# Graph stage written out, the elu sum moved from GpSimd to VectorE, ranks by five matmuls

## The edit

Four edits, in one diff. The graph stage is written out in full: `PEEL1` becomes the number of groups, so the loop of `slots` is empty, and no `hold` needs its dummy. POOL no longer sums: in its place it subtracts 1 from the rows of `xb` in place (`minus_one`, group t-2, behind the two `power` steps). DVE drops the in-place `ex` step and sums `min(exp, 1) + rr` itself (`d_x2`, behind `d_probs`). The ranks come from one matmul over all 40 columns of `hot` (which has a fifth, zero block) and four over shifted blocks; the fifth block of the result is the count.

```diff
-    with eng.Fori(peeled // RING, (peeled + looped) // RING) as k:
-        for j in range(RING):
-            emit(Group(k * RING + j, j))
+    if looped:
+        with eng.Fori(peeled // RING, (peeled + looped) // RING) as k:
+            for j in range(RING):
+                emit(Group(k * RING + j, j))
...
-    DEPTH1, PEEL1 = 7, 12
+    DEPTH1, PEEL1 = 7, NG
...
-        hot = sb("hot", [P, 2, TPG, NE], BF16)
+        hot = sb("hot", [P, 2, TPG + 1, NE], BF16)
...
+            nc.gpsimd.memset(hot[:], 0.0).then_inc(consts, 1)
...
-            def add(t):
-                g = back(t, 4, NG)
-                if g is None:
-                    return
-                after(pool, S["elu_pos"], g)
-                after(pool, S["elu_neg"], g)
-
-                plain(pool, landed(sent[g.two], g, TPG, RING))
-                nc.gpsimd.tensor_tensor(rowb[:, g.ring, :, 0:C], ex[:, g.two], rr[:, g.two],
-                                        ALU.add).then_inc(S["x2_ok"], 1)
+            def minus_one(t):
+
+                g = back(t, 2, NG)
+                if g is None:
+                    return
+                hold(pool, of(S["fn_ok"], g))
+                nc.gpsimd.tensor_scalar(xb[:, g.ring], xb[:, g.ring], 1.0, -1.0, ALU.mult,
+                                        ALU.add).then_inc(S["xm1_ok"], 1)
...
             def slot(t):
-                add(t)
                 send(t, range(TPG))
...
                       lambda g: rstd[:, g.two], "rstd_ok", "fn_ok")
+                minus_one(t)
                 number(t)
...
-                for b in range(TPG):
-                    nc.tensor.matmul(ps_rank[:, b, :], before[:], hot[:, g.two, b, :], start=True, stop=(b == 0))
-                    for a in range(b):
-                        nc.tensor.matmul(ps_rank[:, b, :], ones_bf[:], hot[:, g.two, a, :], start=False,
-                                         stop=(a == b - 1))
-                for b in range(TPG):
-                    m = nc.tensor.matmul(ps_tot, ones_bf[:], hot[:, g.two, b, :], start=(b == 0), stop=(b == TPG - 1))
+                nc.tensor.matmul(ps_rank, before[:], hot[:, g.two], start=True, stop=False)
+                for k in range(1, TPG + 1):
+                    m = nc.tensor.matmul(ps_rank[:, k:TPG + 1, :], ones_bf[:], hot[:, g.two, 0:TPG + 1 - k, :],
+                                         start=False, stop=(k == TPG))
...
+                after(dve, S["xm1_ok"], g)
                 V.scalar_tensor_tensor(rr[:, g.two], bank(B_H), 0.0, xb[:, g.ring], ALU.max,
                                        ALU.add).then_inc(S["elu_pos"], 1)
-                V.tensor_scalar(ex[:, g.two], ex[:, g.two], 1.0, -1.0, ALU.min, ALU.add).then_inc(S["elu_neg"], 1)
+
+            def d_x2(t):
+
+                g = back(t, 4, NG)
+                if g is None:
+                    return
+                after(dve, S["elu_pos"], g)
+                plain(dve, landed(sent[g.two], g, TPG, RING))
+                V.scalar_tensor_tensor(rowb[:, g.ring, :, 0:C], ex[:, g.two], 1.0, rr[:, g.two], ALU.min,
+                                       ALU.add).then_inc(S["x2_ok"], 1)
...
                 d_probs(t)
+                d_x2(t)
                 d_v(t)
```

More of the change, by code:

```diff
@@ L204, in build @@
         ps_gate = ps[:, B_TR, :].rearrange("p (t h e) -> p t e h", t=TPG, e=QUAD)[:, :, 0:NE, :]
-        ps_rank = ps[:, B_SM, 128:128 + TPG * NE].rearrange("p (t e) -> p t e", e=NE)
-        ps_tot = ps[:, B_SM, 192:192 + NE]
+        ps_rank = ps[:, B_SM, 128:128 + (TPG + 1) * NE].rearrange("p (t e) -> p t e", e=NE)
         def bank(b):
@@ L219, in build @@
                  "lg_ps", "relu_ok", "mask_ok", "leaky_ok", "nmax_ok", "probs", "rsum_ok", "probs_n", "pT_ps", "pT_ok",
-                 "hout_ps", "expm", "elu_neg", "elu_pos", "x2_ok", "bn_ok", "bn2_ok",
+                 "hout_ps", "expm", "xm1_ok", "elu_pos", "x2_ok", "bn_ok", "bn2_ok",
                  "stats2", "var_eps2", "rstd2_ok", "xn_ok", "xT_ps", "xT_ok", "xlo_ok", "hid_ps", "hid_ok",
@@ L295, in load_weights @@
                 if n == 1:
-                    sp.wait_ge(consts, 23)
+                    sp.wait_ge(consts, 24)
                     for dst, src in ((w1g[:], g_w1), (w1f[:], f_w1), (b1f[:], f_b1.rearrange("(h p) -> p h", p=P)),
@@ L364, in _ @@
             nc.gpsimd.memset(wg[:], 0.0).then_inc(consts, 1)
-            pool.wait_ge(consts, 13)
+            nc.gpsimd.memset(hot[:], 0.0).then_inc(consts, 1)
+            pool.wait_ge(consts, 14)
             nc.gpsimd.affine_select(out=far[:], in_=far[:], compare_op=ALU.not_equal, fill=NEG / SLOPE, base=0,
@@ L380, in _ @@
             nc.gpsimd.tensor_copy(tok[:], tok_i[:]).then_inc(consts, 1)
-            pool.wait_ge(consts, 23)
+            pool.wait_ge(consts, 24)
             pool.dma_start(rows[NE * REGION:NE * REGION + P, :], padrow[:]).then_inc(pad0_sent, 16)
@@ L466, in _ @@
             nc.tensor.transpose(ps[:, 0, P:2 * P], a12_sb[:], ident[:]).then_inc(setup_pe, 1)
-            pe.wait_ge(consts, 23)
+            pe.wait_ge(consts, 24)
             pe.wait_ge(setup_dve, 2)
@@ L1054, in d_gate @@
                     after(dve, S["rank_ps"], g, 2)
-                    V.tensor_tensor(hot[:, g.two], hit[:, g.two], wide(hmx[:, g.two]),
+                    V.tensor_tensor(hot[:, g.two, 0:TPG], hit[:, g.two], wide(hmx[:, g.two]),
                                     ALU.is_equal).then_inc(S["hot_ok"], 1)
@@ L1077, in d_route @@
                     after(dve, S["carried"], g, 1)
-                    V.tensor_tensor(pos[:, g.two], ps_rank, carry[:].unsqueeze(1).to_broadcast([P, TPG, NE]),
+                    V.tensor_tensor(pos[:, g.two], ps_rank[:, 0:TPG, :], carry[:].unsqueeze(1).to_broadcast([P, TPG, NE]),
                                     ALU.add).then_inc(S["pos_ok"], 1)
@@ L1081, in d_route @@
                     after(dve, S["pos_ok"], g)
-                    V.tensor_tensor(carry[:], ps_tot, carry[:], ALU.add).then_inc(S["carried"], 1)
-                    V.tensor_tensor(pos2[:, g.two], pos[:, g.two], hot[:, g.two], ALU.mult).then_inc(S["pos_hot"], 1)
+                    V.tensor_tensor(carry[:], ps_rank[:, TPG, :], carry[:], ALU.add).then_inc(S["carried"], 1)
+                    V.tensor_tensor(pos2[:, g.two], pos[:, g.two], hot[:, g.two, 0:TPG], ALU.mult).then_inc(S["pos_hot"], 1)
                 if k == 2:
```

## What the kernel has to compute

```python
h = feat @ W                                   # feat = layernorm(x)
logits = (h @ a_1).T + h @ a_2 + (h @ a_12) @ h.T
e = where(adj > 0, leaky_relu(logits, 0.2), -9e15)
h_out = feat @ W_1 + (softmax(e) @ feat) @ W_2
x = x + elu(h_out)
...
H = gelu(xn @ W1 + b1)                         # xn = layernorm(x)
probs = softmax(H @ Wg + bg); assign = argmax(probs)
x = x + probs[assign] * (H @ Wd[assign] + bd[assign])
```

## Baseline

| | |
|---|---|
| median of three runs | 723.3 us (721.51 to 723.45) |
| the profiled execution | 726.1 us |
| its span on the core | 724.3 us |
| busy in the span | PE 86%, DVE 71%, ACT 64%, POOL 63%, weight loads 70% |
| granted TensorE clock, mean of the span | 0.96 of full speed |
| from the first sum (line 402) to the last | 33.9 to 427.4 us, 32 of them |
| expert stage | from about 466 us to the end |

### One profiled run, no edit

One profiled execution on the slowest core, in us unless ns is written; L12 is line 12 of the kernel. 1 busy time (PEld: TensorE's weight loads), 2 busy tenths in 40 slices (PEclk: granted clock), 3 DMA queues, 4 the chain that ended last, 5 costly groups with the idle time before them and its releaser, 6 DMA issues. The chain is left out here.

```text
span 724.3 us, 18298 instructions
## 1 busy us (share of the span) xinstructions
PE 620.6 (86%) x4458; PEld 509.7 (70%) x4459; DVE 514.5 (71%) x2173; ACT 466.3 (64%) x972; POOL 452.9 (63%) x692
## 2 busy tenths in 40 slices
PE   3789989898898898898888875089999999999994
PEld 2667777676676667676666653079889898888993
DVE  4689999898888889789888854446564655555561
ACT  1569989888788897798888963153535444353540
POOL 5134767777777777777777664306656565655566
PEclk9999999999999999999999997589999999999997
DMA  4522121121211212112111000313222232223220
GB/s 135 155 64 64 57 77 57 57 75 49 76 56 44 80 52 69 59 48 73 59 44 53 24 30 26 91 27 81 75 75 74 73 81 67 78 70 79 70 64 28
DMA packets 66302, 47.33 MB, mean 65 GB/s; under 512 B 9143, under 2 KB 60855, under 8 KB 66258
## 3 DMA queue, kind: packets, MB, share of 16 engines
q1 hardware_dynamic: 56626, 29.15, 15.1%
q0 software_dynamic: 8480, 17.13, 7.4%
q10 hardware_dynamic: 1152, 0.54, 0.3%
HBM read 29.13 MB, written 18.17 MB: 65 GB/s over the span
## 5 line engine op out<-in xcount | busy, mean ns | idle before, releaser
L841 ACT ACTIVATE hT<-ps,b1f 128x512 f32<-128x512 f32 x136 | 93.4, 690 | 126.7 <-PE ps L572 125.6
L452 POOL DMA_INDIRECT out<-xb,desti x136 | 133.2, 979 | 49.5 <-issue 49.5
L425 POOL DMA_INDIRECT rows<-rowb,desti x128 | 132.0, 1031 | 43.0 <-issue 35.8
L693 PE MATMUL ps<-wd,hT 128*128 x1088 | 126.9, 275 | 0.0
L570 PE MATMUL ps<-xT_hi,w_hi 128*128 128x512 f32 x264 | 116.2, 440 | 10.2 <-issue 3.3
L693 PEld LDWEIGHTS ps<-wd,hT 128*128 128x128 f32 x1088 | 124.2, 192 | 0.1
L572 PE MATMUL ps<-xT_lo,w_hi 128*128 128x512 f32 x264 | 107.1, 406 | 0.0
L571 PE MATMUL ps<-xT_hi,w_lo 128*128 128x512 f32 x264 | 106.8, 405 | 0.0
L402 POOL TENSOR_TENSOR rowb<-ex,rr 128x512 f32<-128x512 f32 x32 | 46.3, 1447 | 68.9 <-DVE ex L980 38.0
L790 ACT ACTIVATE hT<-ps,b1f 128x512 f32<-128x512 f32 x128 | 82.3, 691 | 2.6 <-PE ps L572 2.0
L1185 DVE TENSOR_TENSOR xT_lo<-ps,xT_hi 128x512 fp32r<-128x512 f32 x34 | 23.5, 691 | 71.2 <-ACT xT_hi L832 56.6
(11 more groups left out here) (152 smaller groups left out, 1441.6 us busy)
## 6 DMA issues: line engine op xcount, KB each, us to landing
rowb<-rows SPq DMA_DIRECT2D x132, 66.0 KB
xb<-x SPq DMA_DIRECT2D x32, 256.0 KB, 2.9
adjb<-adj SPq DMA_DIRECT2D x32, 256.0 KB, 3.3
out<-xb,desti POOLq DMA_INDIRECT x136, 2.3
rows<-rowb,desti POOLq DMA_INDIRECT x128, 2.3
bd<-L_ffn_bd SPq DMA_DIRECT2D x1, 512.0 KB, 6.0
rows<-padrow ACTq DMA_DIRECT2D x4, 66.0 KB, 2.0
rows<-padrow SPq DMA_DIRECT2D x4, 66.0 KB, 1.9
```

The costliest lines, as they stand in the source:

```text
L425: nc.gpsimd.indirect_dma_start(rows[:, :], bass.IndirectOffsetOnAxis(desti[:, g.ring, b:b + 1], 0), rowb[:, g.ring, b, :], None, bounds_ch ...
L452: nc.gpsimd.indirect_dma_start(out_rows[:, :], bass.IndirectOffsetOnAxis(ctok[:, q.ring, b:b + 1], 0), cout[:, q.ring, b, :], None, bounds ...
L693: m = nc.tensor.matmul(bank(B_Y + q.two)[:, b, :], chT[:, q.two, h, b * P:(b + 1) * P], wd[:, bass.ds(w * (NCH * C) + h * C, C)], start=(h ...
L841: nc.scalar.activation(chT[:, q.two, h, :], ps[:, B_CHID + h, :], ACT.Gelu, bias=b1f[:, h:h + 1]).then_inc(C_["hid"], 1)
```

## On the chip

New time over old: 0.954, so faster.

The change takes **689.6 us** (median of four runs, 688.4 to 694.1) against 723.4 us before; the ratio is **0.954**, with a 95% interval of 0.950 to 0.958. The profiled execution took 690.3 us with a span of 688.5 us, 35.8 less than the span before.

The account below looks back on a forecast made before the run. A ring of waits through POOL and DVE was taken to bound the graph stage; slots at 11.4 us and the tail save 43.9, 726.1 to 682.2 profiled, 679 us as median, range 666 to 700.

Parts of the forecast that it names:

- The ring: Graph stage: closed ring of waits through POOL and DVE sets the slot, 12.32 us before, 10.8 + 0.47 = 11.28 after.
- First send: POOL, graph slot: starts 1.54 us after `rr` instead of 2.57, waiting for `desti`; shrinks the cycle of waits by 1.03.
- Writing out: Graph stage's twenty loop slots: lose POOL's dummy instructions and register steps, 0.74 us a slot.
- The hold: DVE's `fn` waits for POOL's new subtraction on `xb` (0.6 us): 0.47 us a slot.
- The rival without a hold: `fn` runs beside POOL's subtraction; engines' own work bounds, slot 11.06, hence 671 us (667 at ACT's); chance 0.15.
- The rival with the long hold: POOL's subtraction costs 1.27, `fn` waits 1.14: 694 us, or 702 if the mask is met too; chance 0.17.
- the third rival: Written-out code stalls POOL ahead of sends, 1.77 us each: one a slot 724 us, two 768; chance 0.06.
- the sends at 5.20: POOL, graph slot: sends from 93.99 until the second layer norm's power at 99.19, taken as 5.20 us.
- the mask's 0.5: Graph slot: power's first step on POOL took 0.73 beside DVE's mask, 0.22 undisturbed; the 0.5 should go.
- the sum (43.9): Whole kernel: 39.8 us from 25 slots at 11.4, 3.1 from three later slots, some 1 from the last.
- The tail: Three slots after slot 32, with no `fn` left to hold: lose 1.03 us each, 3.1 in all.

Follow-up runs that it names:

- the three together: The change with the subtraction beside `rr`, the mask ahead of `stats` and the sum behind `f2`; 674.0 us, ratio 0.932 to the kernel before.

## Afterwards

### Why the prediction was right, and where it missed

**The ring, and what the moved sum does to it: right.** The ring that the earlier trace rows gave is the one that sets the slot after, with the pieces in the same places. First send 1.54 behind `rr`, as worked out; `pr` at 0.68; the sum on DVE is not waited for by the ring; no wait for old sends shows at it.

**Writing out: right in kind, somewhat small.** 0.74 for each of 20 slots was 14.8 us; the run of it alone gave 19: the written-out slots settle at 12.18 rather than at the 12.40 of the first ones. That the dummies are the cause was argued and stays so. The other edits alone, in the loop, gave 12 (724.6 to 712.4), with the loop's fetch against them; the two add up to 31 of the change's 34.

**The hold: the mechanism and the size right, the victim wrong.** `minus_one` takes 0.62 (0.60 had been taken) and the hold is 0.39 (0.47); but an operation with two inputs, the second on `pos`, stands just ahead of `fn` on VectorE, and the forecast had not looked at it: in 16 slots it is `pos` that is held, in the other nine `fn`. The rival without a hold (671) is out by the rows, and by the run that leaves the subtraction out: even then the slot is 11.34, not 11.06. The rival with the long hold (694 and 702) rested on 1.27 for the step and is out by the 0.62. No gap of the third rival's kind stands in the 25 written-out slots; the one of slot 35 is there as before, 2.14 us in place of 1.77.

By the rule of the Trainium skill, page "SBUF — State Buffer", section "Who interferes with whom", that the forecast weighed, `pos` with its two inputs had to be excluded, `fn` as a tensor-scalar operation could be, and `rr`, which reads only one tensor in SBUF, could run. The runs show all three: 0.57 in place of 0.18, 1.49 in place of 1.11, and 0.66 unchanged.

**The step that failed: the pieces of the ring were priced as if nothing else would meet.** The forecast took the sends at 5.20 and let the mask's 0.5 go, for a slot of 11.28 by the ring and 11.4 in the sum. The sends take 5.44: `pr`, moved behind the sum, is under way when the first send starts (1.54 for it; 1.10 without that). The rows had the hint: the 1.36 of the earlier trace rows stands beside the end of `pr`, the 1.10 of the earlier trace rows beside none. And the forecast had the mask only 0.07 behind the power's first step (6.46 against 6.39); the longer sends use that up, and the mask comes back in seven slots, 0.22 each, 0.06 on average. From `xn` to `rr` it is 3.17 in the short slots, where the 2.64 of slot 9 and the forecast's hold make 3.11. The 0.24, 0.06 and 0.06 on top of 11.28 give 11.64; measured is 11.65. That is 0.25 above the 11.4 for each of 25 slots, 6.3 of the 8.1 us by which the profiled span's gain (35.8) misses the sum (43.9).

**The tail: wrong.** The three slots from 32 to 35 were to lose 1.03 each by the shorter ring and lost 1.1 together. By `rr` they take 10.71, 10.21 and 11.43, against 11.12, 10.95 and 11.36 before. The third was not bound by the ring even before; timeline of DVE in the kernel before:

```profile
420.69 0.29 DVE L1032 TENSOR_REDUCE gsum<-ps 128x32 f32<-128x128 f32 x1 [2.35 <-PE ps L614]
```

and two rows of these slots in the change:

```profile
365.63 1.51 DVE L1013 TENSOR_SCALAR xn<-rowb 128x128 f32<-128x128 f32 x4 [0.37 <-POOL rowb L393]
...
385.09 0.29 DVE L1038 TENSOR_REDUCE gsum<-ps 128x32 f32<-128x128 f32 x1 [2.58 <-PE ps L613]
```

VectorE waits for PE's gate in the third slot, 2.35 us before and 2.58 after, so that slot had nothing to give: 1.1 of the 2.0 us that the three slots fall short. In the other two, with no `fn` left, the subtraction meets `xn` (1.51 in place of 1.11), 0.4 in each; that this is the other 0.9 is read from the rows and was not tried. The step had carried the steady slot's ring into slots whose waits had not been read.

### What to carry to other kernels

When a ring of waits is shortened, write down for each long operation of VectorE what GpSimd does in that moment, after the change and not before it: here two of the three collisions, taken away alone, came back as another, and only the three together brought the slot next to the floor of TensorE's work. Where an edit makes a hardware loop's body longer, look for instruction transfers in its turns and at the time behind its branch, even for a handful of instructions. A saving per slot holds only for slots that the same waits bound, so the waits of a pipeline's tail are read before it is priced.

### What was not expected of the hardware

- VectorE's jump back costs 2.8 to 3.7 us in loops of 292 and 297 instructions, and about 0.3 in one of 285.
- An indirect DMA issued by GpSimd is held at its beginning by a VectorE operation with two inputs in SBUF that is under way (0.97 to 1.30, 1.10 to 1.54), and not by one that begins 0.5 us later, nor by `xT_lo` with one input in PSUM (1.09).
- A small operation pays as much as a large one: 128x32 on `pos` waited 0.39 us for 128x512 on POOL, and POOL's 128x4 step 0.47 us for the mask.
